# Edge attributes loaded as whole rows and spread on the chip, with the first scatters moved into the rank stage

### Which function is being tuned?

```python
h = relu(layernorm(x))
msg = h[src] + edge_attr_64                      # E x 64
mean = segment_sum(msg, dst, N) / max(deg, 1)
h = (1 + eps) * h + mean
h = relu(batchnorm(h @ W1 + b1)); h = relu(batchnorm(h @ W2 + b2))
x = x + h
h = relu(layernorm(x)); xs = [h]
for l in range(3):
    out1 = seg_mean((h @ lin1_w[l].T)[src], dst, N)
    out2 = seg_mean((h @ lin2_w[l].T)[dst], src, N)
    h = relu(h @ root_w[l].T + root_b[l] + out1 + out2); xs.append(h)
out = x + concat(xs) @ final_w.T + final_b
```

### What was edited?

The attributes are loaded into a buffer `raw` whose row per partition is C * D floats without gaps, and ScalarE copies them in four pieces into `attr`, whose rows are 68 floats wide. The parameter loads are issued behind them in the same scope, and the transposes stay in a scope of their own. The ranks of both engines are worked through without a hardware loop; after groups 8, 16, 24, 32 and 49 the places of the groups done are worked out. GpSimd scatters groups 0 to 27 inside the rank scope, after all four copies, and groups 28 to 48 in `normalise_input`.

```diff
-    def spots(self, dve):
+    def spots(self, dve, a, b, done):
...
+        dve.wait_ge(self.ranked, B * b)
...
-    def scatter(self, pool):
-        for g in range(CG):
-            s = g % 4
-            if g >= 4:
-                pool.wait_ge(self.scattered[s], (g // 4) * 16 * B)
-            for c in range(B * g, B * g + B):
+    def scatter(self, pool, g):
+        s = g % 4
+        if g >= 4:
+            pool.wait_ge(self.scattered[s], (g // 4) * 16 * B)
+        for c in [chunk(g, i) for i in range(B)]:
...
+SPOTTED = (8, 16, 24, 32, CG)
+EARLY = 28
...
                 sp.wait_ge(attr_cleared, 1)
-                sp.dma_start(so.attr[0:127, :, 0:D], edge_attr[0:127 * C, :].rearrange("(p c) d -> p c d", c=C)).then_inc(attr_here, 16)
-                sp.dma_start(so.attr[127:128, 0:E - 127 * C, 0:D], edge_attr[127 * C:E, :].rearrange("(p c) d -> p c d", p=1)).then_inc(attr_here, 16)
-                sp.wait_ge(attr_here, 32)
+                edge_attr = a["edge_attr_64"]
+                sp.dma_start(raw[0:127, :], edge_attr[0:127 * C, :].rearrange("(p c) d -> p (c d)", c=C)).then_inc(attr_here, 16)
+                sp.dma_start(raw[127:128, 0:(E - 127 * C) * D], edge_attr[127 * C:E, :].rearrange("(p c) d -> p (c d)", p=1)).then_inc(attr_here, 16)
+                load_parameters(nc, k, so, a, sp)
+
+            @block.scalar
+            def _(act):
+                act.wait_ge(attr_here, 32)
+                for i in range(B):
+                    c = slice(i * CG, (i + 1) * CG)
+                    nc.scalar.copy(so.attr[:, c, 0:D], tiles(raw[:, :])[:, c, :]).then_inc(attr_spread, 1)
 
             @block.gpsimd
             def _(pool):
...
-                nc.gpsimd.memset(so.attr[:, :, 0:D], 0.0).then_inc(attr_cleared, 1)
+                pool.wait_ge(attr_spread, B)
+                pool.wait_ge(ends_there, 3)
+                for g in range(EARLY):
+                    pool.wait_ge(spotted, sum(p <= g for p in SPOTTED) + 1)
+                    sc.scatter(pool, g)
...
-                def group(g, s):
-                    back(rk.one_hot, dve, g, s, 0, CG)
-                    back(rk.read, dve, g, s, 1, CG)
-                by_group(dve, group, 1, CG)
-                rk.spots(dve)
+                rk.ends(dve, ends_there)
+                for g in range(CG + 1):
+                    if g < CG:
+                        rk.one_hot(dve, g, g % 4)
+                    if g >= 1:
+                        rk.read(dve, g - 1, (g - 1) % 4)
+                    if g in SPOTTED:
+                        rk.spots(dve, [0, *SPOTTED][SPOTTED.index(g)], g, spotted)
...
             @block.gpsimd
             def _(pool):
-                sc.scatter(pool)
+                for g in range(EARLY, CG):
+                    sc.scatter(pool, g)
+                sc.all_there(pool)
```

### What did one profiled run look like?

One profiled execution on the slowest core, in us unless ns is written; L12 is line 12 of the kernel. 1 busy time (PEld: TensorE's weight loads), 2 busy tenths in 40 slices (PEclk: granted clock), 3 DMA queues, 4 the chain that ended last, 5 costly groups with the idle time before them and its releaser, 6 DMA issues. The chain is left out here.

```text
span 3881.2 us, 57099 instructions
## 1 busy us (share of the span) xinstructions
PE 3065.8 (79%) x14649; PEld 2287.0 (59%) x14649; DVE 2447.8 (63%) x5072; ACT 1175.5 (30%) x3754; POOL 2123.2 (55%) x1771
## 2 busy tenths in 40 slices
PE   6660332788879989978578998978998997899888
PEld 1110000455554443266468888868888886888887
DVE  9980996555543336678635855862783784487376
ACT  0000220122222214366423443323343332334333
POOL 1000774888800000077568787728777764877874
PEclk9875555665655559978757977985995897698598
DMA  0001443222215435599614944851792683287275
GB/s 18 19 19 26 139 142 120 36 47 47 44 40 160 145 99 129 125 272 319 222 46 146 310 143 136 263 208 22 236 302 60 208 270 130 73 288 246 57 211 169
DMA packets 317980, 552.52 MB, mean 142 GB/s; under 512 B 89101, under 2 KB 89419, under 8 KB 317627
## 3 DMA queue, kind: packets, MB, share of 16 engines
q1 hardware_dynamic: 228155, 471.47, 36.5%
q0 software_dynamic: 78400, 52.30, 7.9%
q10 hardware_dynamic: 11200, 25.91, 2.4%
HBM read 267.89 MB, written 281.55 MB: 142 GB/s over the span
## 5 line engine op out<-in xcount | busy, mean ns | idle before, releaser
L770 POOL DMA_INDIRECT layer_msg<-m_tab,kept_other x1176 | 1386.3, 1179 | 535.6 <-issue 319.7
L745 PE MATMUL layer_ps_ring<-layer_msg,layer_oh 128*128 x7140 | 1122.3, 329 | 188.4 <-POOLq L56 126.3
L745 PEld LDWEIGHTS layer_ps_ring<-layer_msg,layer_oh 128*128 128x128 f32 x7140 | 1099.3, 244 | 244.6 <-issue 239.5
L723 DVE TENSOR_TENSOR layer_oh<-kept_lanes,kept_match 128x1024 f32<-128x1024 f32 x450 | 550.9, 1226 | 670.4 <-PE layer_ps_ring L745 669.4
L755 ACT ACTIVATE layer_mean<-layer_ps_ring,kept_inv 128x64 f32<-128x64 f32 x2400 | 525.1, 330 | 1249.6 <-PE layer_ps_ring L745 1248.1
L337 POOL DMA_INDIRECT sorted<-early_pay,early_spot x196 | 203.9, 1041 | 642.2 <-POOLq L93 582.7
L337 POOL DMA_INDIRECT sorted<-attr_attr,early_spot x196 | 193.7, 988 | 429.0 <-POOLq L93 369.5
L770 POOL DMA_INDIRECT msg_own<-h_tab,early_other x196 | 327.8, 1673 | 103.6 <-issue 57.9
L745 PE MATMUL edges_ps_ring<-msg_own,edges_oh 128*128 x1190 | 237.2, 386 | 80.3 <-DVE edges_oh L723 35.4
L745 PEld LDWEIGHTS edges_ps_ring<-msg_own,edges_oh 128*128 128x128 f32 x1190 | 226.9, 294 | 99.2 <-issue 99.1
L755 ACT ACTIVATE edges_mean<-edges_ps_ring,kept_inv 128x64 f32<-128x64 f32 x400 | 87.5, 330 | 429.4 <-PE edges_ps_ring L745 429.4
(11 more groups left out here) (247 smaller groups left out, 4243.1 us busy)
## 6 DMA issues: line engine op xcount, KB each, us to landing
layer_y<-y_tab SPq DMA_DIRECT2D x200, 256.0 KB, 4.6
m_tab<-layer_m SPq DMA_DIRECT2D x100, 512.0 KB, 4.4
layer_turned_in<-t_tab SPq DMA_DIRECT2D x150, 256.0 KB, 4.4
y_tab<-layer_y SPq DMA_DIRECT2D x150, 256.0 KB
z_tab<-layer_mean SPq DMA_DIRECT2D x150, 256.0 KB, 3.7
layer_z<-z_tab SPq DMA_DIRECT2D x150, 256.0 KB, 3.2
m_tab<-fin_m SPq DMA_DIRECT2D x50, 512.0 KB
t_tab<-layer_rows_t SPq DMA_DIRECT2D x100, 256.0 KB, 3.2
```

The lines of the kernel that those rows point to most:

```text
L723: self.nc.vector.tensor_tensor(self.oh[:, at % 3], self.k.lanes[:, :].unsqueeze(1).to_broadcast([P, 8, P]), self.k.match[:, d, 8 * n:8 * n ...
L745: add = self.nc.tensor.matmul(self.ring[:, bass.ds(place, D)], self.oh[:, hot % 3, q, :], msg[:, bass.ds(chunk, D)], start=False, stop=Tru ...
L770: self.nc.gpsimd.indirect_dma_start(out=to(q), out_offset=None, in_=table, in_offset=bass.IndirectOffsetOnAxis(ap=index(q), axis=0), **({" ...
```

### What were the times without the change?

| | before |
|---|---|
| time, median of 3 | 3878.38 us (3875.73 to 3881.05) |
| profiled execution, its own time | 3883.04 us |
| its span in the trace | 3881.2 us |
| VectorE busy, whole span | 2447.8 us (63%) |
| GpSimd busy, whole span | 2123.2 us (55%) |
| start of the parameter scope's first load | 359.65 us |
| start of the sorted tables' first load | 644.58 us |

### What happened to the run time?

Run time stayed within half a per cent, up by 0.28%.

| | before | after |
|---|---|---|
| time, median of 18 runs each | 3877.10 us (3871.22 to 3886.07) | 3888.66 us (3878.84 to 3897.12) |
| span of the profiled execution | 3881.2 us | 3891.4 us |
| normalising scope, VectorE's first instruction | 381.12 us | 418.38 us |
| sorted tables, first load | 644.58 us | 655.28 us |

The ratio is 1.0028, with a 95% interval of 1.0018 to 1.0038, which is about 11 us. In the two profiled executions the tables start 10.7 us later and the span is 10.2 us longer, so there the whole difference stands ahead of the tables.

A forecast was written before the change was run, and what follows sets the result against it. The prediction took the rank scope as bounded by the edge-attribute load, with the early scatters exposed behind it: normalising scope 62 us later, 22 us shorter, so 40 us slower, 3917 us, range 3885 to 3950.

The forecast's parts named there:

- One DMA engine: Edge-attribute load in the rank scope: without gaps, rows on 127 partitions stay on one of 16 engines, share 0.07.
- a load over all engines: Rival, rank scope: long rows use all 16 engines, attributes land by 50 us, kernel about 3782 us; faster had chance 0.17.
- the rate of long rows: Edge-attribute load in the rank scope: some 24 to 25 GB/s without gaps, about 260 us, landing at about 272.
- the sum of 40 us: Whole kernel: normalising scope starts 62 us later and is some 22 us shorter, so 40 us slower.
- A reading that holds for one load only: Rank scope before the change: the edge-attribute load takes 342.65 us for 6.37 MB, 18.6 GB/s with 256-byte pieces.
- Smaller terms: Rank scope's end: copies at most 15 us, 112 scatters 145, closing about 4, transposes and copies 7; next scope near 443.
- What the moved scatters save: Normalising scope: VectorE still needs 237 us, so only the tail from 618 to 644.58 goes, some 22 us.
- The forecast of the sign: Whole kernel: slower, chance 0.77, against same 0.06 and faster 0.17.

### Why was the prediction right in its mechanism and wrong in a size?

- **Main cause.** The change makes two large moves that nearly cancel. Loading without gaps brings the attributes at about 248 us instead of about 357. But the 28 groups that were to be scattered beside the ranks cannot start before that, and by then the ranks are nearly done: 112 scatters run from 260.0 to 401.5 us, ranks end at 284.7, and the barrier holds all other engines until 411.6. With these scatters put back into the normalising scope, and nothing else altered, the kernel took 3797.3 us, 91 us less than the kernel before beside it, and the sorted tables started 101.6 us earlier than in the changed kernel; with 14 groups instead of 28 they started 73.9 us earlier. Early scattering hence turned a gain of 91 us (644.6 to 553.6, at the start of the tables) into a loss of 10.7. Of that gain some 15 us are the parameter loads, now done before their scope opens (21.0 us from its first memset to the normalising scope before, 6.4 after).

- **One DMA engine.** The prediction said that whole rows on 127 partitions stay on one of 16 engines, as the keys' load did at 0.07 of the DMA engines. That was right: 0.07 while the load ran. Cut by partitions into 112 and 15, the same load filled 0.88 of the engines and was done by 42 us, the scatters were hidden beside the ranks, and the kernel took 3771.1 us, 117 us less than the kernel before beside it. For a load over all engines the prediction had given 3782 us, 96 us less. The Trainium skill, DMA: Bandwidth & Descriptors, section "Why a DMA increments its semaphore by 16 and not by 1", states that 127 partitions give one engine; the 0.07 of the uncut load agrees.

- **The step that failed is the rate of long rows.** The prediction drew a line through 18.6 GB/s with 256-byte pieces and 21 with 784-byte ones and took 24 to 25 GB/s, 260 us, for rows of 50,176 bytes, so that the load would land at 272. Measured: 6.37 MB between about 11 and 248 us, some 27 GB/s (the 29 GB/s of the window from 30 to 230 us include parameter loads), and ScalarE's first copy at 248.8. That is 23 of the 29 us by which the sum of 40 us was too high. The Trainium skill, DMA: Bandwidth & Descriptors, section "Specifications", gives a ceiling of 435 GB/s for 16 engines, by an estimate 27.2 for one; the measured rate lies just under it. The prediction did not use that number. Its central time of 3917 us was 40 us above the kernel before; the measured 3888.66 is 11.6 above it.

- **A reading that holds for one load only.** The prediction took 342.65 us as the duration of the load with gaps. That figure is how long the issue of the small load of the last partition, behind the large one, kept SyncE's queue. It ends at 355.6, just before the large load's last bytes, so the rate of 18.6 GB/s came out right. In the changed kernel the same issue kept the queue for 110.65 us, while the large load ran to about 248.

- **Smaller terms.** From the start of the copies to the first scatter 11.2 us passed (15 was said), and 112 scatters took 141.5 us (145). Closing took 10.1 us from the end of the last scatter (4 was said), and the transposes and copies behind it 6.8 (7): after 112 scatters the scope closes only 10 us later, where it closes 1.3 us after the ranks if no scatter precedes. The normalising scope started 37.3 us later than before (62 was said).

- **What the moved scatters save.** The prediction said that VectorE's 237 us would still set the normalising scope, and that only its tail, from 618 to 644.58 us, would go. It was right; only the size was off, since it put some 22 us on a tail whose two ends lie 26.6 apart. VectorE was busy for 224.9 of 236 us (226.2 of 237 before), and the scope went from 263.5 to 236.9 us. The scope thus became 26.6 us shorter, and the sum as measured is 37.3 - 26.6 = 10.7 us.

- **The gaps and the sign.** With the gaps put back under the same early scatters, the kernel took 3987.8 us, 99 us more than the kernel before beside it, and the tables started 97.3 us later than in the changed kernel. Removing the gaps and scattering early thus weigh about the same, 97 and 102 us, and what is left between before and after, 10.7 us, is about a tenth of either. By an estimate from these numbers, a load at some 28 GB/s instead of 27 would have landed 10.7 us sooner and left no difference. The forecast of the sign was right, but with an error of 29 us and a margin of 10.7 it was right in part by luck.

### What carries over to other kernels?

Work moved into an earlier scope is hidden only if its inputs arrive while that scope's other engines are still busy: compare the landing of its last input, and the time that the work takes from there, with the end of what it should hide under, not with the scope's start. Taking the gaps out of this load did not spread it over more DMA engines: on 127 partitions it stayed at a DMA share of 0.07, about 1/16, and the cut into 112 and 15 partitions filled 0.88. And work taken off a scope shortens it only down to the next engine: 27 us of GpSimd's tail could be had here, by an estimate a little over five groups of 5.05 us, and 28 groups were moved. Last, a row that shows how long an issue kept its queue is not the duration of a load: 110.65 us stood there for a load that ended at about 248.

### What did the runs show that was not expected?

A scope that ends on indirect scatters closes late: 9.8 us passed from the end of the last of 196 scatters to the next scope before the change, 10.1 us after 112, and 5.5 us after 56. The transfers do not explain it: after the 112 scatters the last bytes move at 402 to 403 us, and from 403 to 411 no compute engine is busy and the DMA share is 0.00. Why it takes so long, and less after fewer, was not tried. One engine moved 50,176-byte rows at some 27 GB/s, 784-byte rows at 21 and 256-byte pieces at 18.6. SyncE's queue was kept for 110.65 us by the issue of the small load behind the one on a single engine, and the parameter loads behind it went out only between 119 and 254 us; with the load cut by partitions the longest such stay was 27.2 us, and they were out by 48 us.
